# Masked queries of a gated cross-attention block: formed by ScalarE from PSUM instead of by GpSimd

## The diff under test

ScalarE applies mask and bias at once, with one activation for each of the two halves and each of the two heads of a pair, and writes the masked queries. GpSimd copies them to the high part and subtracts. VectorE forms the masked bias once. ScalarE waits for GpSimd's subtraction of the batch before, where it waited for the rounding.

```diff
+        bq_msk = sb("bq_msk", [P, DC, 2])
...
-                for h in range(2):
-                    mask = q_mask[:, h:h + 1].broadcast_to([P, DC * SQ]).rearrange("p (k q) -> p k q", k=DC)
-                    gp.tensor_tensor(q_msk[:, :, h, :], q_raw[:, :, :], mask, ALU.mult)
-                    last = gp.tensor_tensor(split[:, a % 2, :, QHI + SQ * h:QHI + SQ * h + SQ], q_raw[:, :, :], mask, ALU.mult)
-                last.then_inc(s_qhi, 1)
+                msk = q_msk[:, :, :, :].rearrange("p k h q -> p k (h q)")
+                gp.tensor_copy(split[:, a % 2, :, QHI:QHI + QW], msk).then_inc(s_qhi, 1)
                 gp.wait_ge(s_qhi, a + 1)
-                gp.tensor_tensor(split[:, a % 2, :, QLO:QLO + QW], q_msk[:, :, :, :].rearrange("p k h q -> p k (h q)"),
-                                 split[:, a % 2, :, QHI:QHI + QW].bitcast(f32), ALU.subtract).then_inc(s_qlo, 1)
+                gp.tensor_tensor(split[:, a % 2, :, QLO:QLO + QW], msk, split[:, a % 2, :, QHI:QHI + QW].bitcast(f32), ALU.subtract).then_inc(s_qlo, 1)
...
+            def masked_queries(a):
+                if a == 0:
+                    act.wait_ge(s_bqm, 1)
+                act.wait_ge(s_msk, 1)
+                wait(act, s_qlo, a)
+                for m in range(DC):
+                    for h in range(2):
+                        last = act.activation(q_msk[:, m, h, :], ps[:, BB_, SQ * m:SQ * m + SQ], ACT.Identity, bias=bq_msk[:, m, h:h + 1], scale=q_mask[:, h:h + 1])
+                last.then_inc(s_q_raw, 1)
...
                         act.wait_ge(s_q_ps, a + 1)
-                        wait(act, s_qhi, a)
-                        for m in range(DC):
-                            last = act.activation(q_raw[:, m, :], ps[:, BB_, SQ * m:SQ * m + SQ], ACT.Identity, bias=bq_sb[:, m:m + 1])
-                        last.then_inc(s_q_raw, 1)
+                        masked_queries(a)
...
+                    if i == FIRST and k == 2:
+                        dve.wait_ge(s_wq, 32)
+                        for m in range(DC):
+                            last = dve.tensor_scalar(bq_msk[:, m, :], q_mask[:, :], bq_sb[:, m:m + 1], None, ALU.mult)
+                        last.then_inc(s_bqm, 1)
```

More of the change, by code:

```diff
@@ L71, in flamingo @@
         xn, xn_t = sb("xn", [SQ, EMB]), sb("xn_t", [P, DC, SQ])
-        q_raw, q_msk = sb("q_raw", [P, DC, SQ]), sb("q_msk", [P, DC, 2, SQ])
+        q_msk = sb("q_msk", [P, DC, 2, SQ])
         KLO, QHI, KHI, QLO = 0, SKP, KQ, KQ + SKP
@@ L135, in flamingo @@
         s_bv, s_bvb, s_bo_ps = sem("s_bv"), sem("s_bvb"), sem("s_bo_ps")
+        s_bqm = sem("s_bqm")
         s_pv0 = sem("s_pv0")
@@ L647, in third_batch @@
                 act.wait_ge(s_q_ps, 3)
[L648 to L651, removed]
+                masked_queries(2)
                 act.wait_ge(s_stack[0], stacked(0))
```

## What the kernel has to compute

```python
Q = split_heads(query @ Wq + bq)          # query = layernorm(x[b]), 112 x 256
K = split_heads(key @ Wk + bk)            # key = value = ctx[b], 375 x 256
V = split_heads(value @ Wv + bv)
scores = einsum('bhqd,bhkd->bhqk', Q, K) / sqrt(16)
attn = softmax(scores, axis=-1)
out = einsum('bhqk,bhkd->bhqd', attn, V) @ Wo + bo
x = x + tanh(g_xattn) * out
x = x + tanh(g_ffn) * moe(layernorm(x))   # 8 experts of 256-352-256, top 2
```

## Baseline

| | |
|---|---|
| time, median of 3 runs | 874.59 us (873.34 to 875.23) |
| the profiled execution's own time, its span | 867.24 us, 865.5 us |
| granted TensorE clock, mean | 0.99 of full speed |
| busy share: TensorE, VectorE, ScalarE, GpSimd | 96%, 57%, 48%, 55% |
| last batch's queries on ScalarE start at | 532.7 us |

### Its profile

One profiled execution on the slowest core, in us unless ns is written; L12 is line 12 of the kernel. 1 busy time (PEld: TensorE's weight loads), 2 busy tenths in 40 slices (PEclk: granted clock), 3 DMA queues, 4 the chain that ended last, 5 costly groups with the idle time before them and its releaser, 6 DMA issues.

```text
span 865.5 us, 21468 instructions
## 1 busy us (share of the span) xinstructions
PE 829.2 (96%) x7209; PEld 676.5 (78%) x7209; DVE 494.2 (57%) x1163; ACT 417.4 (48%) x1086; POOL 475.9 (55%) x570
## 2 busy tenths in 40 slices
PE   8899999999999999999999999889999999999995
PEld 6578888888888888888788888767777777777773
DVE  4666677776777777876777777644532222222221
ACT  3356656655666566566555666554322222222221
POOL 6444443445456636555645555444777765656652
PEclk9999999999999999999999999989999999999998
DMA  6867677767676676776656664483444443444332
GB/s 166 211 153 183 178 176 179 184 165 169 157 184 149 157 163 150 173 165 164 157 116 151 153 159 100 99 246 63 61 65 61 65 64 61 68 67 62 62 56 31
DMA packets 100066, 112.29 MB, mean 130 GB/s; under 512 B 29500, under 2 KB 81348, under 8 KB 99960
## 3 DMA queue, kind: packets, MB, share of 16 engines
q1 hardware_dynamic: 79944, 92.48, 43.8%
q0 software_dynamic: 18512, 17.60, 12.9%
q10 hardware_dynamic: 1504, 0.85, 0.4%
HBM read 35.48 MB, written 17.53 MB: 61 GB/s over the span
## 4 chain that ended last, share of the span: by engine, by line
PE 84%; DVE 7%; DMA 4%; issue 2%; ACT 1%; POOL 1%; ACTq 0%; POOLq 0%; DVEq 0%
PE ps L1414 17%; PE ps L1475 9%; PE ps L1159 9%; PE ps L1142 9%; PE ps L1127 8%; PE ps L1170 8%; PE ps L1165 7%; DVE negmax L865 4%; DMA stack<-negmax_t 3%; PE ps L1270 3%; PE ps L1329 3%; PE ps L1433 2%; PE ps L1358 2%; PE ps L1262 1%; PE ps L1244 1%
## 5 line engine op out<-in xcount | busy, mean ns | idle before, releaser
L865 DVE TENSOR_REDUCE negmax<-ps 112x2 f32<-112x750 f32 x256 | 239.8, 938 | 125.6 <-PE ps L1159 123.9
L588 ACT ACTIVATE probs<-ps 125x448 f32<-125x448 f32 x384 | 209.0, 545 | 134.7 <-PE ps L1127 130.2
L1127 PE MATMUL ps<-stack 97*125 97x224 f32 x768 | 190.0, 331 | 7.9 <-DMA stack<-negmax_t 6.7
L387 POOL DMA_DIRECT2D stack<-negmax_t x128 | 68.2, 536 | 204.5 <-ACT negmax_t L641 104.4
L1127 PEld LDWEIGHTS ps<-stack 97*125 97x125 f32 x768 | 128.5, 190 | 35.7 <-DMA stack<-negmax_t 7.4
L1159 PE MATMUL ps<-stack 96*112 96x376 f32 x512 | 137.7, 350 | 9.3 <-DVE negmax L865 8.2
L503 POOL DMA_INDIRECT out_dram<-y,idx x63 | 100.5, 1595 | 72.2 <-issue 36.6
L685 ACT ACTIVATE silu<-ps 128x352 f32<-128x352 f32 x63 | 29.3, 465 | 184.4 <-PE ps L1414 184.3
L1078 DVE TENSOR_TENSOR h<-silu,ps 128x352 f32<-128x352 f32 x63 | 32.8, 521 | 145.5 <-PE ps L1414 145.3
L1165 PE MATMUL ps<-wv_sb,ctx_t 128*125 128x256 f32 x384 | 100.2, 383 | 0.7 <-DVE split L855 0.7
L407 POOL DMA_INDIRECT slot_table<-pay,slots_i x64 | 64.1, 1002 | 55.2 <-PE ps L1127 38.6
(11 more groups left out here) (221 smaller groups left out, 1225.7 us busy)
## 6 DMA issues: line engine op xcount, KB each, us to landing
stack<-split SPq DMA_DIRECT2D x252, 150.0 KB
ctx_t<-in_ctx_dram SPq DMA_DIRECT2D x32, 375.0 KB, 3.8
stack<-split SPq DMA_DIRECT2D x127, 94.0 KB
stack<-split SPq DMA_DIRECT2D x127, 56.0 KB
out_dram<-xa SPq DMA_DIRECT2D x32, 112.0 KB, 3.4
xn_scratch<-xn SPq DMA_DIRECT2D x32, 112.0 KB, 3.2
xa<-in_x_dram SPq DMA_DIRECT2D x7, 448.0 KB, 5.1
w_sb<-in_L_ffn_w_dram SPq DMA_DIRECT2D x16, 176.0 KB, 3.1
```

Source lines behind the costliest of these rows:

```text
L387: gp.dma_start(dst[:, :, SKP + SQ * h:SKP + SQ * h + SQ], negmax_t[4 * h:4 * h + 4, half, :].bitcast(f32)).then_inc(s_nmrow[half][c % NSLO ...
L588: act.activation(probs[:, n % NP, :], ps[0:KW, EXPB + k % 2, 0:4 * SQ], ACT.Exp).then_inc(s_exp, 1)
L865: dve.tensor_reduce(negmax[:, half, :, p4], ps[0:SQ, m1:m2 + 1, 0:SK], axis=AX.X, op=ALU.max, negate=True).then_inc(s_max, 1)
L1127: last = pe.matmul(ps[0:KW, EXPB + k % 2, QW * m:QW * m + QW], stack[:, place_of(b), p, KW * ch:KW * ch + KW], stack[:, place_of(b), p, SK ...
```

## Expected

The prediction took TensorE to bound the loop over the batches. From 874.6 us it added 2.6 for TensorE's waits and 0.5 for the start-up and subtracted 0.5 for GpSimd's gain: 877.2 us, range 873.0 to 881.5 us.

## Measured

Slower: a run takes 0.77% more time than it did.

With the change the kernel takes 880.62 us, the median of 10 runs (877.11 to 885.52); before, in 10 runs beside them, 873.96 us (868.55 to 879.61). The ratio is 1.0077, with a 95% interval of 1.0048 to 1.0105: slower by 6.7 us.

What follows compares the result with a forecast made beforehand.

Steps and rivals of the forecast that it cites:

- The place of the loss: Second key projection's weight load in each step: TensorE waits for ScalarE's queries, whose bank it overwrites; ScalarE itself catches up.
- The duration of the four activations: ScalarE's queries of a step: 0.57 us becomes 1.14 us, so TensorE waits 0.18 us in the step shown.
- The half of the steps: Batch loop: the full wait over 29 steps would be 5.2 us; half is taken, 2.6 us, as margins differ.
- GpSimd's gain goes into waits: GpSimd's query work: at least 1.1 us saved per batch, spent in waits before the maxima's issues; 0.5 us gained in all.
- The start-up: Start-up chain that ended last and first batches: two more ScalarE activations there cost some 0.5 us more.
- The prediction's strongest rival: ScalarE's second pair ends before TensorE needs the bank, stacking transfers start earlier: about 872 us; faster by over 0.2%: 0.20.

Runs made afterwards that it cites:

- GpSimd's half alone: Against the kernel before: GpSimd only copies and subtracts, straight from the unmasked queries; masking and scaling left out, ScalarE keeps two activations; 869.92 us, ratio 0.9962.

## Looking back

### Why the prediction had the direction and missed the size

The prediction was 877.2 us, 2.6 us more than before, with a range of 873.0 to 881.5 us; measured were 880.62 us, 6.7 us more than before. **The main cause: TensorE waits in every batch for the PSUM bank that ScalarE's four activations read.** The second key projection's matmuls write over the queries that ScalarE still reads there. With the queries' projection moved to a bank that is free at that time, so that the second key projection need not wait, and all the rest as changed, the kernel took 870.53 us, 0.9964 of the time before. Between that and the whole change lie 1.0077 / 0.9964 = 1.0113, some 9.9 us. Runs at the same mean granted clock of TensorE say the same: at 0.986 and 0.988 of full speed the medians of the changed kernel are 882.39 and 879.41 us, of the kernel before 872.71 and 870.05 us, so the change costs some 9.5 us; with the bank apart it is 872.87 us (one run) and 870.92 us. In the profiles the key projection's matmuls, busy and idle time together, grew by 9.3 us.

**The place of the loss: right.** The prediction said that the second key projection would wait for ScalarE because it overwrites the queries' bank, and that ScalarE itself would catch up. The trace has 18.4 us of waits there, weight loads and matmuls together, where before there were 1.6 us; and with the bank apart, 45 us of ScalarE's work on the queries in place of 18 us cost nothing.

**The duration of the four activations: the step that failed.** The prediction doubled the time of the two activations of before, 0.57 us to 1.14 us, and so expected a wait of 0.18 us in the step that it read, and half of that on average, 2.6 us in all. Measured, in a step of the changed kernel, are 1.41 us and an idle time of 0.41 us before the weight load. Each of the four activations is also longer than one of the two: it takes its scale from a column of SBUF as well as its bias, and takes 422 ns (the median) where the one with the bias alone takes 329 ns. With a constant in place of the scale column it took 330 ns, TensorE's waits fell to 3.1 us, and the kernel took 875.18 us, 1.0009 of before. So of the 9.9 us about 5.9 us are the column's (1.0077 / 1.0009) and about 4 us the number's (1.0009 / 0.9964); each has an uncertainty of some 3.5 us, by the intervals of the two ratios. The Trainium skill, in "ScalarE: Activation LUTs", section "What ACT_TABLE_LOAD costs", states that each per-partition pointer operand adds about 93 ns to an activation; the traces agree, 422 - 329 = 93 ns.

**The half of the steps: too few.** The prediction charged half of the wait that it had worked out for 29 steps, as margins would differ from step to step. The weight load waited in each of the 32 batches, 12.4 us in all. The guess was made from one step whose margin was thin already: 0.39 us between the end of ScalarE's queries and the weight load before the change, against 0.84 us of added work.

**GpSimd's gain goes into waits: right, with the saving per batch put too small.** The prediction expected at least 1.1 us per batch to be saved on GpSimd and 0.5 us of that to reach the kernel's time in all. The copy took 0.57 us, where at most the subtraction's 1.15 us had been assumed, so 1.7 us per batch were saved; GpSimd's idle time before its transfers of the maxima grew from 204.5 to 263.5 us. With GpSimd's half alone, masking left out, the kernel took 869.92 us, 0.9962 of before, 3.3 us less. That gain came with a higher granted clock of TensorE: at the same mean of 0.986 of full speed such runs took 872.85 and 873.65 us and runs of before 871.96 to 873.12 us. So not even the 0.5 us is seen at an equal clock.

**The range: kept with luck.** At an equal clock the change costs some 9.5 us, but 6.7 us were measured, because the changed kernel ran at a higher clock: a mean of 0.9865 in its ten runs against 0.9838 in 29 other runs of the kernel before (for the ten beside it no clock is on record). Without that the time would have been near 883.5 us (873.96 + 9.5, an estimate), beyond the range's end of 881.5 us. The prediction had no term for the clock. Whether GpSimd's shorter work raises it, as the runs of GpSimd's half alone suggest (a mean of 0.990), or something else does, stays open.

**The start-up: 0.5 us was too little.** The prediction added 0.5 us for two more activations in the first batches. In the profiles the first maxima start 1.1 us later (32.87 us after 31.74 us) on the chain that ended last. Of this 0.27 us are there before the third batch's queries are projected (27.66 us after 27.39 us), and the rest comes with ScalarE's work on this batch: three of its activations stand on the chain, for 1.12 us, where one of 0.36 us stood before.

**The way to a faster kernel did not come about.** The prediction's strongest rival, about 872 us, needed ScalarE's second pair of activations to end before TensorE needs the bank in most steps; the weight load waited in all of them.

### What to carry to other kernels

Before work is moved to an engine with idle time, look for who waits for the buffer that this work holds: here 48% busy on ScalarE hid a margin of 0.39 us in the step that was read, and the mean idle time said nothing of it. Price the new instruction by its operands, not by the old instruction's count. And where the wait is for a buffer and not for the data, another free bank may give back what the longer work costs: it did here, with 10.1 us between the medians of the two forms.

### What the runs showed of the hardware

A small VectorE operation between SBUF tiles can be held while GpSimd works on SBUF, and for longer than one of GpSimd's operations. In two kernels where GpSimd kept multiplying the masked queries, the routing's mask operation took 1.98 us in the step that was read, until the fourth of GpSimd's back-to-back operations had ended; in each kernel it took 1.91 to 2.12 us in the six of eight times that fell into GpSimd's run, and VectorE was busy 21 us longer than in the changed kernel, with the operations held beside it. In the kernel before it took 0.46 us, until the first had ended (0.38 to 0.47 us in five of the six times beside GpSimd's run), but once 1.76 us, until the fourth had ended. Outside GpSimd's run it took 0.19 to 0.24 us. What decides between the two was not found. The Trainium skill, in "SBUF — State Buffer", section "SBUF: two separate sides", states that of a VectorE operation with two SBUF inputs and a GpSimd operation that reads SBUF, whichever starts first gets the shared port pair for the whole instruction, and the other is blocked. The row of 0.46 us agrees; the rows of 1.98 and 1.76 us go beyond one instruction, and here the measurement decides.

The granted clock of TensorE differs between executions of one kernel and goes with the time: 29 runs of before had means from 0.978 (880.62 us) to 0.988 (869.05 us). In the start-up one execution had 0.50 of full speed, 1.2 GHz, from 35 to 40 us (and 0.94 from 30 to 35 us) and another 1.00 in both stretches, with 3.90 us of TensorE work from 30 to 35 us in both.
